# Count blocks stored by ScalarE, halves and waits on VectorE, and a load of destinations in 96 + 5 rows

**Trace summary.** How to read it: one execution, slowest core, us unless ns; L and a number is a source line. 1 busy time by engine, 2 the same in 40 slices (tenths; PEclk the granted TensorE clock), 3 DMA queues, 4 the chain that set the end, 5 groups by cost and what they waited for, 6 DMA issues and landing times.

```text
span 6729.2 us, 154648 instructions
## 1 busy us (share of the span) xinstructions
PE 5007.4 (74%) x41308; PEld 4289.7 (64%) x41309; DVE 4695.4 (70%) x13823; ACT 2263.4 (34%) x4082; POOL 3602.0 (54%) x3313
## 2 busy tenths in 40 slices
PE   2111555677888888399978888888888868998997
PEld 1111444567777777377767777777777757776776
DVE  5886788887888887866566666666666666665665
ACT  1000677754444454200044444444444431001000
POOL 3887888867777777000037777777777740000000
PEclk8555667665555555599989999999999978998998
DMA  3222667654444444288824444444444436885886
GB/s 69 59 60 57 242 240 260 255 165 141 139 137 140 139 137 135 64 268 267 261 84 118 118 117 118 118 118 118 118 118 117 118 84 210 268 268 172 267 268 205
DMA packets 758633, 1069.19 MB, mean 159 GB/s; under 512 B 346583, under 2 KB 488567, under 8 KB 758457
## 3 DMA queue, kind: packets, MB, share of 16 engines
q1 hardware_dynamic: 627358, 822.60, 37.8%
q0 software_dynamic: 131200, 245.76, 15.1%
HBM read 831.94 MB, written 235.96 MB: 159 GB/s over the span
## 4 chain that ended last, share of the span: by engine, by line
POOL 47%; PE 26%; issue 14%; DVE 10%; SPq 1%; ACT 1%; DMA 1%; DVEq 0%; POOLq 0%; ACTq 0%
POOL kept_rows L640 24%; POOL gath L650 23%; PE ps L851 14%; PE ps L869 10%; DVE qp L1355 2%; DVE qp L1356 2%; PE ps L679 1%; PE ps L752 1%; PE ps L668 1%; POOL tab L629 0%; SPq L399 0%; DVE tab L1655 0%; DVE tmp L1150 0%; DVE node L1154 0%; DVE node L1147 0%
## 5 line engine op out<-in xcount | busy, mean ns | idle before, releaser
L640 POOL DMA_INDIRECT kept_rows<-table,src_s x1616 | 1994.5, 1234 | 537.0 <-issue 511.5
L650 POOL DMA_INDIRECT gath<-table,src_s x1616 | 1537.9, 952 | 546.8 <-issue 492.5
L726 PE MATMUL ps<-msg,onehot_f 128*128 128x101 f32 (+1 forms) x6464 | 1296.5, 364 | 41.9 <-DVE msg L1535 20.8
L726 PEld LDWEIGHTS ps<-msg,onehot_f 128*128 128x128 f32 x6464 | 1152.8, 268 | 112.8 <-DVE msg L1535 95.2
L851 PE MATMUL ps<-qp,tab 128*128 128x288 bf16 x6120 | 844.0, 287 | 141.4 <-DVEq L1079 141.4
L960 ACT ACTIVATE onehot_f<-onehot 128x512 f32<-128x512 bf16 x808 | 888.6, 1100 | 0.0
L1620 DVE TENSOR_REDUCE msg<-ps 128x96 f32<-128x288 f32 x1473 | 664.4, 451 | 304.6 <-issue 163.3
L1108 DVE TENSOR_TENSOR acc<-acc,ps 128x101 f32 (+1 forms) x3232 | 824.1, 255 | 39.6
L851 PEld LDWEIGHTS ps<-qp,tab 128*128 128x128 bf16 x6120 | 600.3, 98 | 295.3 <-issue 142.1
L964 ACT ACTIVATE msg<-logit 128x16 f32<-128x16 f32 (+1 forms) x808 | 179.7, 222 | 1796.0 <-DVE logit L1737 1125.1
L700 PE MATMUL ps<-ident_bf,onehot 128*128 128x128 bf16 x3232 | 401.8, 264 | 493.5 <-DVE onehot L1087 472.1
(11 more groups left out here) (268 smaller groups left out, 6760.0 us busy)
## 6 DMA issues: line engine op xcount, KB each, us to landing
tab<-alist SPq DMA_DIRECT2D x612, 320.0 KB, 3.1
alist<-tmp SPq DMA_DIRECT2D x272, 512.0 KB, 3.6
tab<-alist SPq DMA_DIRECT2D x528, 256.0 KB, 3.2
fetch<-kept_rows SPq DMA_DIRECT2D x202, 400.0 KB
gath<-fetch SPq DMA_DIRECT2D x404, 200.0 KB
eattr<-in_edge_attr SPq DMA_DIRECT2D x1616, 48.0 KB
onehot_f<-alist SPq DMA_DIRECT2D x153, 288.0 KB, 3.0
onehot_f<-alist SPq DMA_DIRECT2D x132, 256.0 KB, 3.1
```

The source lines that it names most:

```text
L640: pool.indirect_dma_start(kept_rows[:, n % 2, t, :], None, table[0], bass.IndirectOffsetOnAxis(ap=src_s[:, s:s + 1], axis=0)).then_inc(gat ...
L650: pool.indirect_dma_start(gath[:, q * GROUP + j, 0:2 * D], None, table[1], bass.IndirectOffsetOnAxis(ap=src_s[:, s:s + 1], axis=0)).then_i ...
L726: m = mm(ps[:, 6 + q % 2, t * PITCH:t * PITCH + width], onehot_f[:, q, t, :], source(t), start=True, stop=True)
```

**Timings so far.**

| what | before |
|---|---|
| time, median of three runs (lowest to highest) | 6747.24 us (6730.69 to 6751.63) |
| profiled execution's own time / its span | 6731.0 us / 6729.2 us |
| busy in the span: PE / DVE / ACT / POOL | 5007.4 / 4695.4 / 2263.4 / 3602.0 us |
| chain that ended last: POOL gathers of layer 0, of layer 2 | 24%, 23% of the span |
| first instruction of the build on VectorE, first of the pass of layer 0 | 657.97 us, 1404.98 us |
| last gather of layer 0 | 2709.77 us |
| first reduction of the loaded destinations on VectorE | 36.65 us |

**Task.**

```python
def layer0(x, src, dst):                       # attention; self loops are added to src and dst
    h = (x @ W).reshape(n, 4, 24)
    a_src = einsum('nhc,hc->nh', h, att_src); a_dst = einsum('nhc,hc->nh', h, att_dst)
    e = a_src[src] + a_dst[dst]
    e = where(e > 0, e, 0.2 * e)
    ex = exp(e - segment_max(e, dst)[dst])
    alpha = ex / (segment_sum(ex, dst)[dst] + 1e-16)
    out = segment_sum(h[src] * alpha[:, :, None], dst) + bias
    return relu(layer_norm(out + x) * gamma + beta)

x = layernorm(x + layer0(x, src, dst))
x = layernorm(x + layer1(x, src, dst))         # sum of neighbours, scaled by degrees, times a weight
x = layernorm(x + layer2(x, src, dst, edge_attr))  # edge attention with edge features
x = layernorm(x + layer3(x, src, dst))         # two graph convolutions: sums of neighbours again
```

**Patch.** ScalarE issues the store of a finished chunk itself, after the first copy of the next chunk. SyncE's queue is left with `keep_unit` alone in the build, one unit to each of the 68 bodies of four chunks, and in the pass of layer 0 one unit to a body: 102 units are stored ahead instead of 80. GpSimd's first gather waits for the step sources instead of the whole setup, and the four iotas follow after the fourth unit. In the build VectorE waits for the first mark of a chunk before it issues the second; in the sort each exchange is cut in two halves, each a min and a max. The flag that lets the edges be loaded for the sort is set before the setup of layer 0's self terms. The destinations are loaded as 96 and 5 rows in two transfers instead of 101 in one.

```diff
+DST_PARTS = ((0, TILE_ROWS // 16 * 16), (TILE_ROWS // 16 * 16, TILE_ROWS))
+IOTAS_AFTER = 4
+SOURCES = 2 + -(-NSC // 4)
...
-KEPT_SORT, KEPT_KEYS, KEPT_LISTS = 28, 4, 4
-KEPT_BUILD = LBODIES // 3 * 2
+KEPT_SORT, KEPT_KEYS = 30, 4
+KEPT_BUILD = LBODIES
 KEYS_AFTER = KEPT_SORT + KEPT_KEYS
-KEPT_AHEAD = KEYS_AFTER + KEPT_LISTS + KEPT_BUILD
+KEPT_AHEAD = KEYS_AFTER + KEPT_BUILD
...
         def _(sp):
-            sp.dma_start(tmp[0:TILE_ROWS, 0:16 * P // D + 1, :].rearrange("p a b -> p (a b)")[:, 0:16 * P].bitcast(I32),
-                         ins["dst"].rearrange("(p t) -> p t", p=TILE_ROWS)).then_inc(s_load_dst, 16)
+            dst_rows = ins["dst"].rearrange("(p t) -> p t", p=TILE_ROWS)
+            for a, b in DST_PARTS:
+                sp.dma_start(tmp[a:b, 0:16 * P // D + 1, :].rearrange("p a b -> p (a b)")[:, 0:16 * P].bitcast(I32),
+                             dst_rows[a:b, :]).then_inc(s_load_dst, 16)
             xv = ins["x"][0:(NB - 1) * P, :].rearrange("(w p) c -> p w c", p=P)
...
-            def store_chunk(r, n):
-
-                sp.wait_ge(bank_free[BANKS_A - 1], n + 2)
-                sp.dma_start(alist[:, bass.ds(n * (CH * P), CH * P)], made[:, r, :]).then_inc(chunk_moved[r], 16)
-
-            for n in range(KEYS_AFTER, KEYS_AFTER + KEPT_LISTS):
-                keep_unit(n, n % 2)
-
-            def store_body(i):
-                for r in range(RING):
-                    store_chunk(r, sp.snap(i * RING + r))
-
-            with sp.Fori(0, KEPT_BUILD // 2, 1) as i:
-                for part in range(3):
-                    store_body(sp.snap(i * 3 + part))
-                    if part:
-                        keep_unit(sp.snap(i + (KEYS_AFTER + KEPT_LISTS) // 2), part - 1)
-            for n in range(KEPT_BUILD // 2 * 3 * RING, LBODIES * RING):
-                store_chunk(n % RING, n)
+            with sp.Fori(0, LBODIES // 2, 1) as i:
+                for part in range(2):
+                    keep_unit(sp.snap(i + KEYS_AFTER // 2), part)
...
-            rounds = (ITERS - 1) // 8
-            with sp.Fori(0, rounds, 1) as k:
-                unit = 0
-                for b in range(8):
-                    load_body(sp.snap(k * 8 + (b + 1)))
-                    for _ in range(2 if b % 4 == 3 else 1):
-                        keep_unit(sp.snap(k * 5 + (KEPT_AHEAD // 2 + unit // 2)), unit % 2)
-                        unit += 1
-            for i in range(rounds * 8 + 1, ITERS):
-                load_body(i)
-                for n in range(KEPT_AHEAD + rounds * 10 + (i - rounds * 8 - 1), KEPT if i == ITERS - 1 else KEPT_AHEAD + rounds * 10 + (i - rounds * 8)):
-                    if n < KEPT:
-                        keep_unit(n, n % 2)
+            with sp.Fori(0, ITERS // 2, 1) as k:
+                for half in range(2):
+                    keep_unit(sp.snap(k + KEPT_AHEAD // 2), half)
+                    load_body(sp.snap(k * 2 + (1 + half)))
...
-            pool.wait_ge(s_ready, READY["pass0"])
-            g.iota(pcol, [[P, LCOLS]], base=0, channel_multiplier=1, allow_small_or_imprecise_dtypes=True).then_inc(s_const, 1)
-            g.iota(v49, [[NB, NV]], base=NB, channel_multiplier=0, allow_small_or_imprecise_dtypes=True).then_inc(s_const, 1)
-            for a, b in ((0, MORE_AT), (MORE_AT, LS)):
-                g.iota(step_row[:, a:b], [[1, b - a]], base=0, channel_multiplier=0, allow_small_or_imprecise_dtypes=True).then_inc(s_const, 1)
+            def number_steps():
+                pool.wait_ge(s_ready, READY["pass0"])
+                g.iota(pcol, [[P, LCOLS]], base=0, channel_multiplier=1, allow_small_or_imprecise_dtypes=True).then_inc(s_const, 1)
+                g.iota(v49, [[NB, NV]], base=NB, channel_multiplier=0, allow_small_or_imprecise_dtypes=True).then_inc(s_const, 1)
+                for a, b in ((0, MORE_AT), (MORE_AT, LS)):
+                    g.iota(step_row[:, a:b], [[1, b - a]], base=0, channel_multiplier=0, allow_small_or_imprecise_dtypes=True).then_inc(s_const, 1)
...
                     pool.indirect_dma_start(key_rows[:, c, :], None, key_dram,
                                             bass.IndirectOffsetOnAxis(ap=step_tile[:, c:c + 1], axis=0)).then_inc(s_steps, 16)

-            pool.wait_ge(s_table, TABLE_STORED[0])
+            pool.wait_ge(s_setup_dve, SOURCES)
             for n in range(KEPT):
+                if n == IOTAS_AFTER:
+                    number_steps()
                 if n == KEYS_AFTER:
                     gather_step_keys()
                 if n > 1:
...
-            def copy_chunk(r, i, i16):
-                n1 = act.snap(i * RING + (r + 1))
-                act.wait_ge(chunk_moved[r], i16)
+            def store_chunk(r, n, made_):
+
+                act.wait_ge(bank_free[BANKS_A - 1], made_)
+                act.dma_start(alist[:, bass.ds(n * (CH * P), CH * P)], made[:, r, :]).then_inc(chunk_moved[r], 16)
+
+            def copy_chunk(r, i, first=False):
+                n1 = i * RING + (r + 1) if first else act.snap(i * RING + (r + 1))
+                act.wait_ge(chunk_moved[r], i * 16 + 16 if first else act.snap(i * 16 + 16))
                 for j in range(BANKS_A):
                     act.wait_ge(bank_full[j], n1)
                     nc.scalar.activation(made[:, r, j * 4 * P:(j + 1) * 4 * P], ps[:, j, :], ACT.Copy).then_inc(bank_free[j], 1)
+                    if j == 0 and not (first and r == 0):
+                        store_chunk((r - 1) % RING, i * RING + r - 1 if first else act.snap(i * RING + (r - 1)), n1)
...
-            with act.Fori(0, LBODIES, 1) as i:
-                i16 = act.snap(i * 16 + 16)
+            for r in range(RING):
+                copy_chunk(r, 0, first=True)
+            with act.Fori(1, LBODIES, 1) as i:
                 for r in range(RING):
-                    copy_chunk(r, i, i16)
+                    copy_chunk(r, i)
+            store_chunk(RING - 1, LBODIES * RING - 1, BUILT)
...
-            dve.wait_ge(s_load_dst, 16)
+            dve.wait_ge(s_load_dst, 16 * len(DST_PARTS))
...
                 make_onehots(q, q * GROUP)
+            chain(v.memset(sort_src[:, (SB - 1) * P:], 0))
+            chain(v.memset(sort_dst[:, (SB - 1) * P:], NO_NODE))
+            ready("sort")
             dve.wait_ge(s_wrap, 64)
...
-                    links[0] += 1
-                    v.tensor_tensor(new[:, :, 0, :], old[:, :, 0, :], old[:, :, 1, :], ALU.min).then_inc(chain_dve, 1)
-                    chain(v.tensor_tensor(new[:, :, 1, :], old[:, :, 0, :], old[:, :, 1, :], ALU.max))
+                    a = old.shape[1]
+                    for x, y in ((0, a // 2), (a // 2, a)) if a > 1 else ((0, a),):
+                        for half, pick_ in enumerate((ALU.min, ALU.max)):
+                            links[0] += 1
+                            v.tensor_tensor(new[:, x:y, half, :], old[:, x:y, 0, :], old[:, x:y, 1, :], pick_).then_inc(chain_dve, 1)
+                    dve.wait_ge(chain_dve, links[0])
...
-            def build_hot(r, first):
-                for cols_, ring in ((lo_cols, hot_lo), (d_cols, hot_d)):
+            def build_hot(r, first, nth):
+
+                def mark(cols_, ring):
                     pairs = cols_[:, bass.ds(first, CH)].rearrange("p (u h) -> p u h", h=2).unsqueeze(2).broadcast_to([P, CH // 2, P, 2])
-                    o = v.tensor_tensor(ring[:, r % 2, :, :, :], mid(iota2[:, :].rearrange("p (d h) -> p d h", h=2), CH // 2), pairs,
-                                        ALU.is_equal)
-                o.then_inc(hot, 1)
+                    return v.tensor_tensor(ring[:, r % 2, :, :, :], mid(iota2[:, :].rearrange("p (d h) -> p d h", h=2), CH // 2), pairs,
+                                           ALU.is_equal)
+
+                mark(lo_cols, hot_lo).then_inc(hot_half, 1)
+                dve.wait_ge(hot_half, nth)
+                mark(d_cols, hot_d).then_inc(hot, 1)
...
-                    build_hot(r, at if last else dve.snap(at))
-
-            chain(v.memset(sort_src[:, (SB - 1) * P:], 0))
-            chain(v.memset(sort_dst[:, (SB - 1) * P:], NO_NODE))
+                    build_hot(r, at if last else dve.snap(at), n1 + 2 if last else dve.snap(i * RING + (r + 3)))
+
+            make_signs()
             dve.wait_ge(s_table, TABLE_STORED[0])
-            ready("sort")
-            make_signs()
             make_keys()
             sort_keys()
             ready("sorted")
             list_tables()
             dve.wait_ge(s_lists, 144)
             for r in range(2):
-                build_hot(r, r * CH)
+                build_hot(r, r * CH, r + 1)
```

More of the change, by code:

```diff
@@ L116 @@
 LTURNS = [(k, c, min(c + 8, LCOLS)) for k in range(2) for c in range(0, LCOLS, 8)]
-assert KEPT % 2 == 0 and KEPT_AHEAD % 2 == 0 and KEPT_BUILD % 2 == 0 and 2 * ITERS == KEPT and KEPT_AHEAD + (ITERS - 1) // 8 * 10 >= 2 * ITERS - 2
+assert KEYS_AFTER % 2 == 0 and LBODIES % 2 == 0 and ITERS % 2 == 1 and 2 * ITERS == KEPT == KEPT_AHEAD + ITERS - 1
```

(5 more changed lines are left out.)

**Forecast.** GpSimd's gathers of layer 0 were taken to bound the kernel from the sort to the end of that pass. Pass -180, build -75, start -15 and -5, sort +15 sum to -260 us: 6490 us, 8 in 10 between 6430 and 6630.

**Outcome.** Faster: a run takes 3.4% less time than it did.

The changed kernel takes 6517.29 us (median of three runs, 6512.48 to 6518.85) against 6747.24 us before. The ratio is 0.9664, with a 95% interval of 0.9649 to 0.968: faster by 3.4%. The profiled execution of after took 6512.48 us, its span is 6510.7 us.

A forecast was written before the change was run, and what follows sets the result against it.

The forecast's parts named there:

- about -180 us: Pass of layer 0: VectorE's wait for stored rows, 0.50 us in each of some 360 slots, goes, about -180 us.
- A wait between the marks lets a gather in at nearly every mark: Build: gathers at nearly every mark, not one per 2.27 us pair; a unit fits a body of about 10 us.
- the other side: Build: gathers once per pair of marks, only 36 of 68 units done; pass waits some 330 us; ends near 6770 us.
- net about -75 us: Build: ScalarE's own stores free it from SyncE's queue (VectorE felt 107.1 us), less added wait and store issue; about -75 us.
- about 0.1 us: Build: the added wait costs VectorE about 0.1 us in each of 272 chunks, as does ScalarE's store issue.
- -15 and -5 us: Start: -15 us where SyncE's queue stood 31.43 us behind the 101-row transfer; -5 from loading the edges earlier.
- +15 us: Sort: the shorter exchange instructions cost some +15 us.

**Why the prediction was right, and where its parts were not.**

6490 us was said, with a range of 6430 to 6630, and 6517 was measured. The main cause is the pair of a wait and a schedule. In the kernel before, GpSimd's gathers for layer 0 set the length of both the build of the count matrices and the pass of layer 0. In the build VectorE makes two compares per chunk of 16 matrices, here called marks; four chunks are a body, and 8 gathers a unit. The wait between the two marks of a chunk lets GpSimd start a gather at each mark instead of at each pair (0.94 us and 0.30 of issue each, where it was 1.97 and 0.30), so that 68 units are gathered in the build at a unit per body; and with 102 units stored ahead instead of 80 VectorE waits 2.8 us for stored rows in the pass, where it waited 186.7. Each half is worth little by itself: with the wait taken out of the changed kernel it took 6771.7 us, more than the 6747.2 before, and with the wait alone put into the kernel before, that one took 6708.9. Together, with the smaller parts, they gave 6517.3.

- **The pass: "about -180 us".** Right in mechanism, a little too large. VectorE's waits for stored rows, 180.8 us in 1200 us of the pass before, are none after, and the pass went from 1346 to 1184 us. The step spread the wait over some 360 slots at 0.50 us each; in fact it came in 24 waits, the longest of 10.1 us, which leaves the sum as it is. What was left out is that a slot (a quarter of a body of the pass) without that wait became slightly longer, 2.90 us (980 us for 338) instead of 2.84; why is open. The length of the pass goes with the schedule of the units: it took 1333 and 1337 us in the two kernels with 80 units ahead, and 1169 to 1173 us in the five with 102. No run changed that schedule alone.
- **A wait between the marks lets a gather in at nearly every mark.** Right. In the profile before, a gather began 0.06 us after a mark and took 1.97 us, 1.03 more than one beside an idle VectorE, which is read as waiting for that mark to end. After, gathers begin 0.05 to 0.15 us before a mark, and 532 of the 539 in the build took 1.0 us or less; before, 125 of 384 did. The time that was given for the other side, 6770 us if gathers get in only once per pair, is what the kernel without the wait measured: 6771.7 us, with VectorE standing 325.5 us before the pass (some 330 were said). That these meet within 2 us is in part luck: by the prediction's own terms 6490 us, 330 more and 19 less for the shorter build (650 us for 669) make some 6800, and how it came to 6770 it does not say. The Trainium skill, page "GPSIMD Engine Reference", section 1, says that GpSimd's interfaces to SBUF are shared with VectorE and contended by instructions with two SBUF inputs. The trace agrees: the marks have two such inputs, and a gather that began just after one took 1.97 us, against 0.94 where VectorE stood idle (from 1010.11 us of the kernel before).
- **The build: "net about -75 us".** It gave -56, and the reason given for it is not what brought it. The step said that SyncE's queue held ScalarE's stores behind the units and that ScalarE's own stores would free them. Its terms do not make 75 either: 107.1 us less 0.1 in 272 chunks is 80, and 53 if ScalarE's issue is taken off as well. With the stores put back on SyncE's queue the changed kernel took 6515.8 us, the same as with them on ScalarE's (6517.3). The queue was only the place where GpSimd's pace was felt: in the build before, GpSimd was busy or issuing for 766 of 775 us, and SyncE stood on its units. The 145.5 us that ScalarE waited for stores fell to 1.7 us on the shared queue, once the gathers were quicker. With slow gathers the stores' own queue does what was said of it, but to no gain: without the wait between the marks the build took 616.5 us from its first mark to its last, against 734.9 before, and the pass then stood 325.5 us for units.
- **The wait's cost: "about 0.1 us".** Mis-sized. A chunk takes 2.50 us with the wait and 2.27 without, so it costs 0.23 us, 63 us over 272 chunks, and it does so where GpSimd is idle too. The 272 x 2.50 us are the whole length of the marks in the changed build (679.1 us), and the 119.9 us that VectorE stood idle before, less these 63, make the gain, to about 1 us. At 0.1 us a body would take 9.5 us, too short for a unit of 10.0 (8 gathers of 1.25 us); that the two came out equal was luck. The issue of a store on ScalarE, reckoned at the same size, cost nothing that can be seen, as ScalarE is not what the build waits for (104.8 us of its idle time end on TensorE).
- **The start: "-15 and -5 us", for the destinations in two loads and the edges loaded earlier.** Too small: -34. With the destinations in one load again the sort began 27 us later, so the load is worth 27, and the other 7 are the rest of the change, whose parts were not run apart (with one load it began at 131.0 us, in the kernel before at 138.2). SyncE's queue stood 31.43 us on its second load of x behind the 101-row transfer and 8.36 us without it. With one load that queue came free at 41.36 us instead of 11.15, and 27 of these 30 us were on the path. The transfer's 808 KB had taken until 36.65 us, which is 23 GB/s; as 96 and 5 rows they are there at 6.97. From 22 to 36 us of the kernel before, the core's 16 DMA engines were busy 0.06 of the time, which is one of them; from 2.0 to 6.9 us of the changed kernel 0.83. The Trainium skill, page "DMA: Bandwidth & Descriptors", section "Why a DMA increments its semaphore by 16 and not by 1", says that a transfer is spread over the largest number of engines up to 16 that divides its slowest dimension: 101 rows go to one engine and 96 to sixteen. The trace agrees with that in the two shares.
- **The sort: "+15 us".** The step was that exchanges cut in two halves cost time in the sort. It was +21. With whole exchanges in the changed kernel the first mark of the build came only 11 us earlier, since GpSimd, slower beside whole exchanges, then comes 8.8 us late to the gathers of the sorted keys. That the halves would help GpSimd was not in the prediction.
- **After the pass** the changed kernel lost 12 us that no part of the change explains. From the last reduction of the pass to the end the seven profiles have 3991 to 4007 us, in no order that follows the parts. In the changed kernel 6 of the 12 are in the projection of layer 1, with a granted TensorE clock of 0.50 (1.2 GHz) against 0.66 before in the same stretch (50.2 us against 44.0), and 7 in the gathers of layer 2 (1616 at 956 ns against 952). Why they differ was not tried.

By stages the sum said 260 us and the two spans differ by 219: 18 us too much was expected of the pass and 19 of the build, the sort cost 6 more and the stages after the pass 12, and the start gave 14 more. The medians fell by 230 us, 11 more than the spans, as the profiled execution of the kernel before (6731.0 us) was one of its shortest.

**What to carry to other kernels.**

When a queue serves two producers, ask first which of them it stands on; here moving one of them to another queue gave nothing beside making the slow one faster (6515.8 us with the stores put back, 6517.3 without), and where the gathers stayed slow the wait only moved to the next stage (325.5 us before the pass). When GpSimd issues gathers beside VectorE, compare the period of a gather with the spacing of VectorE's instructions: here a request that came just after one had begun lost 1.03 us each time, nearly a whole instruction of 1.13, and a small wait in the right place may be worth more than it costs, provided that the schedule then uses the gathers it sets free. And look at the first loads of a queue: one of 101 rows held it here for some 30 us longer than the same rows as 96 and 5.

**What the runs showed of the hardware that was not expected.**

A wait of VectorE on its own instruction cost 0.22 to 0.23 us between two bf16 marks of 128x2048 (1.36 us from start to start instead of 1.13 to 1.14), whether GpSimd gathered or not. And in these traces a gather is held by a mark only where it begins after it: at 1001.03 us one begins, the second mark begins 0.15 us later, and the gather ends in its usual 0.94 us inside that mark. Nor does the gather hold the mark, which takes its usual 1.22 us. So in the build a chunk of 2.50 us holds two gathers of 1.25 us, and the two engines stay in step: 532 of 539 gathers took 1.0 us or less.
